# Attention over a 4096-node graph: half of the fp16 copies on ScalarE, and an earlier place for some low passes

**Trace summary.** How to read it: one execution, slowest core, us unless ns; L and a number is a source line. 1 busy time by engine, 2 the same in 40 slices (tenths; PEclk the granted TensorE clock), 3 DMA queues, 4 the chain that set the end, 5 groups by cost and what they waited for, 6 DMA issues and landing times.

```text
span 347.5 us, 4839 instructions
## 1 busy us (share of the span) xinstructions
PE 323.7 (93%) x1676; PEld 174.8 (50%) x1676; DVE 253.2 (73%) x368; ACT 242.3 (70%) x411; POOL 277.9 (80%) x204
## 2 busy tenths in 40 slices
PE   5889989989998999998899998999999999999992
PEld 5445545545454544544455554545545464554632
DVE  3998977678657875678577478868868688686556
ACT  5768777668865986679568658866858578596653
POOL 2811379568999899999998999999899969889732
PEclk9999999999999999999999999999999999999997
DMA  7999949606497649918993776879779998633015
GB/s 212 408 387 423 362 193 378 240 17 241 93 360 303 242 80 347 416 22 288 277 392 86 227 319 242 286 194 358 269 163 356 226 363 203 247 60 62 1 45 197
DMA packets 50567, 83.27 MB, mean 240 GB/s; under 512 B 39024, under 2 KB 39280, under 8 KB 42352
## 3 DMA queue, kind: packets, MB, share of 16 engines
q1 hardware_dynamic: 50544, 82.98, 69.7%
HBM read 71.43 MB, written 2.10 MB: 212 GB/s over the span
## 4 chain that ended last, share of the span: by engine, by line
PE 47%; POOL 25%; ACT 14%; DVE 8%; issue 5%; POOLq 0%; DVEq 0%; ACTq 0%
PE S L836 14%; POOL DL L399 11%; POOL XSL L384 11%; ACT S L487 5%; PE accD L896 5%; PE TZ L860 5%; PE accX L914 3%; PE accX L915 3%; PE accD L876 3%; PE accD L890 3%; PE accD L888 3%; ACT S L489 3%; ACT XH L496 3%; PE accX L925 3%; ACT XSH L504 3%
## 5 line engine op out<-in xcount | busy, mean ns | idle before, releaser
L399 POOL TENSOR_TENSOR DL<-M,DH 128x1024 f16<-128x1024 f32 x64 | 136.4, 2132 | 4.4
L487 ACT ACTIVATE S<-S,scale 128x1024 f32<-128x1024 f32 x72 | 78.6, 1092 | 71.4 <-PE S L836 71.4
L702 DVE SCALAR_TENSOR_TENSOR M<-S,M 128x1024 f32<-128x1024 f32 x56 | 68.3, 1219 | 52.6 <-ACT S L489 52.6
L711 DVE SCALAR_TENSOR_TENSOR M<-S,M 128x1024 f32<-128x1024 f32 x72 | 87.5, 1216 | 12.0 <-ACT S L489 11.9
L395 POOL CAST DH<-M 128x1024 f16<-128x1024 f32 x64 | 66.4, 1037 | 30.5 <-DVE M L711 30.1
L489 ACT ACTIVATE S<-S 128x1024 f32<-128x1024 f32 x72 | 72.6, 1008 | 2.3
L836 PE MATMUL S<-xhi 128*128 128x512 f16 x144 | 54.6, 379 | 4.0 <-DVE M L711 2.5
L836 PE MATMUL S<-xlo,xhi 128*128 128x512 f16 x144 | 54.6, 379 | 0.0
L836 PE MATMUL S<-xhi,xlo 128*128 128x512 f16 x144 | 54.6, 379 | 0.0
L496 ACT ACTIVATE XH<-TZ 128x512 f16<-128x512 f32 x76 | 41.6, 596 | 16.1 <-PE TZ L860 16.1
L717 DVE TENSOR_TENSOR XL<-TZ,XH 128x512 f16<-128x512 f32 x76 | 48.6, 681 | 3.4 <-ACT XH L496 3.2
(11 more groups left out here) (114 smaller groups left out, 334.7 us busy)
## 6 DMA issues: line engine op xcount, KB each, us to landing
M<-in_adj SPq DMA_DIRECT2D x64, 1024.0 KB, 7.1
xrow<-in_x SPq DMA_DIRECT2D x8, 256.0 KB, 4.7
xT<-in_xt SPq DMA_DIRECT2D x8, 256.0 KB, 7.4
out<-xrow SPq DMA_DIRECT2D x8, 256.0 KB, 2.0
XH<-XSH SPq DMA_TRANSPOSE x9, 4.3
XL<-XSL SPq DMA_TRANSPOSE x9, 4.2
wrow<-in_wt SPq DMA_DIRECT2D x1, 64.0 KB, 3.5
biasb<-in_bias SPq DMA_DIRECT2D x1, 64.0 KB, 10.3
```

The lines of the kernel that those rows point to most:

```text
L399: nc.gpsimd.tensor_tensor(DL[t.d % 2][:, part, :], M[slot(t.tileD)][:, part, :], DH[t.d % 2][:, part, :], ALU.subtract).then_inc(s_LD, 1)
L487: nc.scalar.activation(half, half, ACT.Tanh, scale=scale[:, :]).then_inc(s_tanh, 1)
L702: nc.vector.scalar_tensor_tensor(tile, S[:, part, :], PSCALE, tile, ALU.mult, ALU.mult) \
L711: nc.vector.scalar_tensor_tensor(tile, S[:, part, :], PSCALE, tile, ALU.mult, ALU.mult) \
```

**Old kernel.**

| what | value |
|---|---|
| time, median of 3 (lowest, highest) | 349.84 us (349.74, 350.06) |
| the profiled execution: time, span | 349.47 us, 347.5 us |
| granted TensorE clock, mean | 0.995 |
| TensorE matmul busy | 323.7 us, 93% |
| GpSimd busy | 277.9 us, 80% |
| VectorE busy | 253.2 us, 73% |
| ScalarE busy | 242.3 us, 70% |
| shares of the chain that ended last | PE 47%, POOL 25%, ACT 14%, DVE 8%, issue 5% |

**Computes.**

```python
y = norm(x, axis=-1)
A = x @ x.T / (y @ y.T)              # cosines, symmetric, 4096 x 4096
A = tanh(A * b / 8.0) * 8.0
A = exp(A) * adj                     # adj is given, not symmetric
A = A / sum(A, axis=-1)
out = layernorm(x + (A @ x) @ W.T + bias)
```

**Patch.** The fp16 copy of the second half of a straight tile (DH, chunks 2 and 3) is issued by ScalarE instead of GpSimd in all units below 30 that are split into high and low parts, and in the queued units 30 and 32. In a unit that isn't queued it stands at the end of ScalarE's list for that unit, ahead of the mean; for a queued unit it stands in the next unit's list, behind the first half's exponentials. GpSimd keeps the first half's copy and both differences. On TensorE, in the six units where the unit before is the first of its row block (so that no mirrored passes of two units before stand in the list), the low passes of the straight tile (low_D) stand right behind its high passes, ahead of the third and fourth turned bank, and not behind them. One semaphore becomes two.

```diff
+        SHARED = 30
         QUEUED = (8, 12, 16, 19, 23, 26, 28, 30, 32)
...
+            t.highA = t.split and (g in QUEUED or g < SHARED)
+            t.dA = sum(o.highA for o in units)
+            t.dP = 2 * t.d - t.dA
...
                     if t.queued and h == 1:
                         low_queued(t, 1)
-                    pool.wait_ge(s_mD, 2 * t.g + h + 1)
-                    nc.gpsimd.tensor_copy(DH[t.d % 2][:, part, :], M[slot(t.tileD)][:, part, :]).then_inc(s_HD, 1)
+                    if h == 0 or not t.highA:
+                        pool.wait_ge(s_mD, 2 * t.g + h + 1)
+                        nc.gpsimd.tensor_copy(DH[t.d % 2][:, part, :], M[slot(t.tileD)][:, part, :]).then_inc(s_HDP, 1)
                     if t.queued and h == 0:
                         low_queued(t, 0)
-                    pool.wait_ge(s_HD, 2 * t.d + h + 1)
+                    if h == 1 and t.highA:
+                        pool.wait_ge(s_HDA, t.dA + 1)
+                    else:
+                        pool.wait_ge(s_HDP, t.dP + h + 1)
...
+            def high_D(t):
+                part = slice(2, C)
+                if t.d >= 2:
+                    act.wait_ge(s_aggD, t.g - 1)
+                act.wait_ge(s_mD, 2 * t.g + 2)
+                nc.scalar.activation(DH[t.d % 2][:, part, :], M[slot(t.tileD)][:, part, :], ACT.Copy).then_inc(s_HDA, 1)
...
                 for h in range(2):
-                    if g not in FINISH:
+                    if g not in FINISH or h == 0:
                         exponentials(t, h)
-                    elif h == 0:
-                        exponentials(t, 0)
+                    if h == 0 and p1 is not None and p1.queued:
+                        high_D(p1)
+                    if g in FINISH and h == 0:
                         exponentials(t, 1)
...
+                if t.highA and not t.queued:
+                    high_D(t)
...
                 for c in range(C):
                     m = C * t.k + c
-                    if c % 2 == 0:
-                        pe.wait_ge(s_HD, 2 * t.d + c // 2 + 1)
+                    if c == 2 and t.highA:
+                        pe.wait_ge(s_HDA, t.dA + 1)
+                    elif c % 2 == 0:
+                        pe.wait_ge(s_HDP, t.dP + c // 2 + 1)
...
+                alone = p1 is not None and p1.split and p2 is not None and not p2.pair
+                if alone:
+                    low_D(p1)
                 if p2 is not None and p2.pair and not soon:
                     high_X(p2)
...
-                if p1 is not None and p1.split:
+                if p1 is not None and p1.split and not alone:
                     low_D(p1)
```

More of the change, by code:

```diff
@@ L137, in adj_attention_layernorm @@
         s_mX = sem("s_mX")
-        s_HD = sem("s_HD")
+        s_HDP = sem("s_HDP")
+        s_HDA = sem("s_HDA")
         s_LD = sem("s_LD")
```

**After the run.** Run time went up by 1.8%.

The changed kernel takes 356.49 us (355.69 to 356.92) against 349.88 us, a ratio of 1.0185 with a 95% interval of 1.0171 to 1.0199. It is slower by 6.6 us, outside the range that was given.

What follows compares the result with a forecast made beforehand. The prediction took TensorE, busy 93% of the span, as the bound. Won 4 us on GpSimd's waits, less 1, plus 1.5 by low passes, less 3 in units with a mean: 1.5 us below 349.84, so 348.3 us, range 346.4 to 350.6.

Steps and rivals of the forecast that it cites:

- What could be won: TensorE's waits for GpSimd's last difference in nine queued units, about 4.5 us; 4 us of it taken as won.
- The moved low passes: In TensorE's gap ahead of the turned bank, waiting for XL: low passes put there were taken to win 1.5 us.
- the bound: Most that low passes could win in TensorE's waits for XL: 6 x 0.86 = 5.2 us.
- such a unit costs about 1 us: ScalarE, unit with a mean: next tanh 1.5 us late, about 0.4 us to spare before TensorE's turned bank.
- a tanh 0.3 us late in a unit without a mean: ScalarE without a mean: tanh 0.3 us late, eating the win of the moved low passes but not more.
- 3 us on the units with a mean: ScalarE's copy and mean delay the next tanh: 3 us lost, two units at 1 us, three or four smaller.
- the 1 us that it gave back for later exponentials: Of the 4 us won on GpSimd's waits, 1 us lost because exponentials behind the copy come later.
- The prediction's rival: Full 1.1 us reaches TensorE in six turned units with a mean, low passes win nothing: 352.4 us; slower side's chance 0.19.

**Why the prediction was wrong.**

The main cause of the measured 6.6 us is a wait placed at the end of ScalarE's in-order list. In 20 of the 29 units concerned the new fp16 copy stands there, waits for VectorE's last mask of the unit, and holds up the next unit's tanh; in six of the eight units with a mean the 1.17 us of the mean comes on top, behind the copy. With these 20 copies back on GpSimd the changed kernel takes 344.40 us. Twenty useless copies at that place that wait for nothing give 345.98 us; with the wait for the last mask they give 355.82 us, nearly the 356.49 us of the full change.

- What could be won was read rightly. TensorE waited for GpSimd's last difference in the nine queued units (those whose mirrored tile is turned by DMA); that wait fell from 3.1 to 0.4 us, and with only these nine copies on ScalarE, added to the moved low passes, the time falls from 348.17 to 344.40 us, by 3.8 us. The prediction had 4 us.
- The moved low passes were put at 1.5 us. Alone they win 1.8 us (350.0 to 348.17), within the full change 0.8 to 1.5 us (357.3 or 358.04 to 356.49, by the executions at the same clock or by the medians). The size is about right, though the bound counted six places where there are five. In each the filled gap wins 0.86 us, and the next unit gives 0.5 to 0.9 us back to a wait further on.
- The step that failed is the cost on ScalarE: "such a unit costs about 1 us", and a tanh 0.3 us late in a unit without a mean. The prediction put 3 us on the units with a mean, and 4 us in all if the 1 us that it gave back for later exponentials is counted here. The 20 copies cost 12.1 us (344.40 to 356.49). By the lengths of TensorE's units, the full change against the one with only the nine queued copies, the six units behind a mean (12, 14, 16, 18, 23, 25) account for 8.8 us, units 11 and 22, each two units behind one, for 1.5 us, and units 8 and 28, with no mean near, for 1.5 us.

Why the term was so much too small: the prediction took the time of unit 11's last mask, 115.2 us, from the kernel before and added one copy and one mean to it. But the new copies had already delayed unit 11's tanh, and the masks that the next copy waits for hang on that tanh. The time from a unit's first cosine matmul to its tanh, in us, shows the delay handed on:

| unit | before | full change | full change, mean ahead of the copy |
|---|---|---|---|
| 10 (behind unit 9's mean) | 1.49 | 2.31 | 1.49 |
| 11 | 1.49 | 2.27 | 1.49 |
| 12 (behind unit 11's mean) | 1.49 | 3.94 | 2.81 |

Unit 9's mean, behind its copy, made unit 10's tanh 0.8 us late; unit 10's copy then waited for masks that came late and handed the delay to unit 11, with no mean between, and unit 11's copy and mean added their own. With the mean ahead of the copy, unit 11 starts without delay, though unit 10's copy stands there as before.

So this is a loop (tanh, exp, masks, copy, next tanh) and not a single delay. From tanh to tanh in unit 11, tanh and exp take 2.14 us until the first mask starts (107.77 to 109.91), VectorE's four masks and two XL back to back and the hand-over take 5.91 us (to 115.82), the copy 0.96 us, the mean 1.17 us, 10.18 us together. Before the change the same stretch took 8.62 us (107.26 to 115.88), which was the length of TensorE's unit. In the changed kernel unit 12 began 8.51 us after unit 11, and unit 12 grew from 9.51 to 11.90 us, of which 0.5 us comes with the moved low passes alone. Less the mean the loop is 9.01 us, and where the mean stood ahead of the copy it measured 9.07 us (107.35 to 116.42): still longer than TensorE's unit 11. Units 8 and 28, with no mean near, grew by 0.73 us each through the copies.

The order of mean and copy is the largest part of it. With the mean ahead of the copy, where it fills the time in which the copy waits, the kernel takes 348.64 us, 7.9 us less than the full change and 1.4 us less than the kernel before. The other 4.2 us (348.64 to 344.40) is what the 20 copies still cost with the mean out of their way; it wasn't parted further into wait and load with the mean in that place. With the mean behind, the load was 1.6 us (344.40 to 345.98).

The prediction's rival, the full delay of 1.1 us in six units with a mean and nothing won by the low passes, named the right place and gave 352.4 us. It too was 4 us short: it had 6.6 us for the 20 copies where they cost 12.1 us, with 8.8 us and not 6.6 us in the six units behind a mean, and nothing in units 8, 11, 22 and 28. That it left out the low passes' win made its miss smaller, not larger.

**What to carry to other kernels.**

When an operation moves to another engine, cost its wait and not only its time: ask what it waits for at its new place, what stands behind it in that in-order list, and whether what stands behind feeds the thing it waits for. If it does, a loop has been closed. Hold its length (not the one delay) against the length of the bounding engine's step, and take the times anew from the first unit on. And independent work (here a mean of 1.17 us) belongs ahead of an operation that waits, where it fills idle time, not behind it.

**What the runs showed of the hardware.**

The copy cost the same on either engine, 1037 ns on GpSimd and 1054 ns on ScalarE for 128 x 1024 fp32 to fp16. Taking 28 us of work off GpSimd left VectorE's instructions unchanged (masks 1216 ns before, 1214 ns after), and the TensorE clock was granted at 0.995 in both, so by these rows no engine became slower by the change, and the 6.6 us is waiting. The granted clock of 0.995 is the higher of its two levels, 2.4 GHz, nearly all the time.
